# A four-layer graph network on one core: the tail of each layer in parts, and the spread of the head scalars inside the pick

## The edit

Three things are changed; the arithmetic on each element stays the same.

**The tail of a layer in parts.** The parts are now 0 to 14, 14 to 28, 28 to 40 and 40 to 49. For each part DVE does h + x (`convolved`), then the sum with the hidden product of the part before it (`hidden`), then the first rmsnorm of the part and the second rmsnorm of the part before it. PE transposes and multiplies by parts (`tail_of_layer`), and the transposes and scalars of the next layer follow by parts too, into bank 5 in place of bank 0. The input x for the residual behind layer 3 is loaded into a tile of its own (xin) ahead of layer 3's tail.

**The spread of the heads inside the pick.** SP issues heads_in between the one-hot loads of chunk 39 and 40 (MID = 40). DVE does the first scan behind its maximum of chunk 39, the scan of the carries behind chunk 41 and the last scan behind chunk 43; PE's two small transposes stand behind chunks 41 and 43. Layer 0 keeps the old order.

**Half of the gathers behind the next scatters.** Of the 74 gathers of records (and of weights) 37 stay where they were, and 37 follow scatter_heads of the next layer.

```diff
-PARTS = [(0, 12), (12, 24), (24, 36), (36, NB)]
+PARTS = [(0, 14), (14, 28), (28, 40), (40, NB)]
+MID = 40
...
 # SP
+                more_loads(1, MID // OR)
+                heads_in(k)
+                more_loads(MID // OR, NCH // OR)
...
-            sp.wait_ge(x_ready, 2 * LAYERS + 1)
-            sp.dma_start(V[:, 0:NB - 1, :], whole).then_inc(x_back, 16)
-            sp.dma_start(V[0:LAST, NB - 1, :], tail).then_inc(x_back, 16)
+            sp.wait_ge(xin_zero, 1)
+            sp.dma_start(xin[:, 0:NB - 1, :], whole).then_inc(x_back, 16)
+            sp.dma_start(xin[0:LAST, NB - 1, :], tail).then_inc(x_back, 16)
...
 # POOL
             for k in range(LAYERS):
                 scatter_heads(k)
+                if k == 1:
+                    records(NRB // 2, NRB)
+                if k == 2:
+                    weights_of_edges(NRB // 2, NRB)
                 gather_ends(k, k + 1)
                 if k == 0:
...
-                    gather_chunks(recs.bitcast(U8), rec_d, 4 * KC)
+                    records(0, NRB // 2)
                 if k == 1:
-                    gather_chunks(wrow, ew_pad.rearrange("(c e) -> c e", e=KC), KC)
+                    weights_of_edges(0, NRB // 2)
...
 # ACT
-                root(PARTS)
-                copy_xt(2 * k + 1)
-                root(ALL)
+                for g, part in enumerate(PARTS):
+                    square(*part)
+                    if g:
+                        square(*PARTS[g - 1])
+                    root(*part)
+                    if g:
+                        root(*PARTS[g - 1])
+                    copy_xt(*part)
+                    if g and k < LAYERS - 1:
+                        copy_xt(*PARTS[g - 1])
+                square(*PARTS[-1])
+                root(*PARTS[-1])
+                if k < LAYERS - 1:
+                    copy_xt(*PARTS[-1])
...
 # PE
+            def tail_of_layer(k):
+
+                done = 0
+                for g in range(len(PARTS)):
+                    if g == len(PARTS) - 1:
+                        pe.wait_ge(x_ready, 2 * k + 2)
+                    else:
+                        done += 1
+                        pe.wait_ge(part_ready, k * BY_PART + done)
+                    turn(*PARTS[g])
+                    part_products(k, g)
+                    if g:
+                        done += 1
+                    if g and k < LAYERS - 1:
+                        pe.wait_ge(part_ready, k * BY_PART + done)
+                        turn(*PARTS[g - 1])
+                        scalars(k + 1, *PARTS[g - 1])
+                if k < LAYERS - 1:
+                    pe.wait_ge(x_ready, 2 * k + 3)
+                    turn(*PARTS[-1])
+                    scalars(k + 1, *PARTS[-1])
...
+                with pe.Fori(1, MID // OR) as i:
                     for h in range(OR):
...
+                        next_chunk(i, h)
+                for h in range(2):
+                    next_chunk(MID // OR, h)
+                carry_row(2 * k)
+                for h in range(2, OR):
+                    next_chunk(MID // OR, h)
+                carry_column(2 * k)
+                with pe.Fori(MID // OR + 1, NCH // OR) as i:
+                    for h in range(OR):
+                        next_chunk(i, h)
...
 # DVE, the pick
+                with dve.Fori(0, MID // 2) as i:
+                    two_picks(i)
+                dve.wait_ge(heads_loaded, 16 * (k + 2))
+                scan_rows(zF, cont[:, :], ALU.mult, ALU.add, 0.0)
+                two_picks(MID // 2)
+                scan_carries(2 * k, rowc[:, 0, :], ALU.mult, ALU.add, 0.0)
+                two_picks(MID // 2 + 1)
+                link(scan_on(2 * k, zF, zF, cont[:, :], ALU.mult, ALU.add))
+                with dve.Fori(MID // 2 + 2, NCH // 2) as i:
+                    two_picks(i)
...
 # DVE, the tail
+                for g in range(len(PARTS)):
+                    convolved(g)
+                    if g:
+                        hidden(g - 1)
+                    rmsnorm(k, 0, *PARTS[g])
+                    if g:
+                        rmsnorm(k, 2, *PARTS[g - 1])
+                hidden(len(PARTS) - 1)
+                rmsnorm(k, 2, *PARTS[-1])
```

More of the change, by code:

```diff
@@ new lines, in part_products @@
+            def part_products(k, g):
+                lo, hi = PARTS[g]
+                if g >= 2:
+                    pe.wait_ge(part_read, k * len(PARTS) + g - 1)
+                for j in range(lo, hi):
+                    at = 2 * (g % 2) + (j - lo) // 8
+                    mm = nc.tensor.matmul(pb[at][:, (j - lo) % 8 * F:((j - lo) % 8 + 1) * F], xT[0:F + 1, j * P:(j + 1) * P], hidT[:, k, :],
+                                          start=True, stop=True)
+                mm.then_inc(part_psum, 1)
@@ L950, in _ @@
                     pick(k)
-                carries(2 * k)
+                if k == 0:
+                    carries(0)
                 carries(2 * k + 1)
@@ L963, in _ @@
             pick(LAYERS)
-            for n in range(3):
+            for n in range(1, 3):
                 carries(2 * LAYERS + n, back=int(n == 2))
```

241 lines of the change are left out of this document (134 added, 107 removed).

## The computation

```python
# stage 0, four layers; W, b, Wa, nw, nb, hW, hb, hnw, hnb are the layer's own
m = x[src] @ W.T + b
s = x[dst] @ W.T + b
logit = m @ Wa[:, :64].T + s @ Wa[:, 64:].T
a = exp(leaky_relu(logit, 0.2))
n = segment_sum(a, dst)
h = relu(x / where(n == 0, 1, n))
x = rmsnorm(h + x, nw, nb)
y = relu(x @ hW.T + hb)
x = rmsnorm(x + y, hnw, hnb)
...
# stage 1: the same kind of logit per edge (el[src] + er[dst] + rel_w[type]),
# a softmax over each node's edges, and a weighted sum of rows
```

## Where the time went without the edit

| | us |
|---|---|
| three runs | 5180.71, 5201.10, 5183.99 (median 5183.99) |
| the profiled execution | 5180.01 |
| its span, first to last instruction | 5178.2 |
| busy in it: PE / DVE / ACT / POOL | 3912.1 / 3482.6 / 2092.9 / 841.4 |
| mean granted clock of PE, as a share of 2.4 GHz | 0.864 |

### Its profile

One profiled execution on the slowest core, in us unless ns is written; L12 is line 12 of the kernel. 1 busy time (PEld: TensorE's weight loads), 2 busy tenths in 40 slices (PEclk: granted clock), 3 DMA queues, 4 the chain that ended last, 5 costly groups with the idle time before them and its releaser, 6 DMA issues.

```text
span 5178.2 us, 235843 instructions
## 1 busy us (share of the span) xinstructions
PE 3912.1 (76%) x108221; PEld 3172.1 (61%) x108221; DVE 3482.6 (67%) x4011; ACT 2092.9 (40%) x2443; POOL 841.4 (16%) x760
## 2 busy tenths in 40 slices
PE   5531863928627528888888888699899799999997
PEld 4430763917617416666666666699799666666665
DVE  5875574774845656777676676655355399999997
ACT  5101011001010017777677676466266154554543
POOL 0665727543234140000000000000000000000000
PEclk8975785957857759999999999899699689999998
DMA  6641342622404321111111111355255100000000
GB/s 162 226 131 32 98 131 58 180 78 74 132 19 121 108 53 53 59 51 53 53 57 53 51 58 51 123 176 175 81 176 177 38 11 9 11 11 11 11 11 16
DMA packets 220717, 411.08 MB, mean 79 GB/s; under 512 B 114530, under 2 KB 138980, under 8 KB 219988
## 3 DMA queue, kind: packets, MB, share of 16 engines
q1 hardware_dynamic: 195960, 389.52, 24.0%
q0 software_dynamic: 23904, 10.76, 1.0%
q10 hardware_dynamic: 184, 0.08, 0.0%
HBM read 291.44 MB, written 112.84 MB: 78 GB/s over the span
## 4 chain that ended last, share of the span: by engine, by line
PE 67%; DVE 9%; issue 8%; POOL 6%; ACT 3%; DMA 1%; SPq 0%; DVEq 0%; ACTq 0%; POOLq 0%
PE psum L1023 18%; PE psum L995 14%; PE psum L1053 12%; PE psum L836 10%; PE psum L983 4%; POOL gath L615 3%; PE psum L896 2%; PE psum L826 2%; POOL heads_d L607 2%; POOL space L621 1%; ACT space L724 1%; DVE space L1521 1%; PE psum L898 1%; PE psum L1062 1%; PE psum L819 1%
## 5 line engine op out<-in xcount | busy, mean ns | idle before, releaser
L729 ACT COPY space<-psum 128x784 f32<-128x784 f32 x1184 | 966.0, 816 | 623.3 <-PE psum L995 621.9
L995 PE MATMUL psum<-space 64*128 64x49 bf16 x56832 | 987.5, 185 | 174.1 <-issue 146.4
L995 PEld LDWEIGHTS psum<-space 64*128 64x128 bf16 x56832 | 854.4, 95 | 383.3 <-issue 275.0
L1023 PE MATMUL psum<-space,X 128*64 128x256 f32 x7252 | 1037.2, 398 | 11.4 <-issue 7.7
L1521 DVE TENSOR_TENSOR space<-space 128x2352 bf16<-128x2352 bf16 x592 | 815.6, 1378 | 0.0
L836 PE MATMUL psum<-table,space 128*128 128x56 bf16 x24300 | 665.8, 188 | 97.1 <-DVE space L1196 77.3
L1517 DVE TENSOR_TENSOR space<-space,V 128x2048 bf16<-128x2048 bf16 x592 | 721.7, 1219 | 0.0
L836 PEld LDWEIGHTS psum<-table,space 128*128 128x128 fp8e4 x24300 | 652.8, 96 | 110.1 <-issue 94.9
L1053 PE MATMUL psum<-space 128*128 128x192 bf16 x7252 | 627.7, 248 | 23.5 <-DVE space L1596 23.5
L724 ACT CAST space<-psum 128x784 uint8<-128x784 f32 x592 | 482.7, 815 | 393.4 <-PE psum L983 390.6
L1516 DVE TENSOR_TENSOR space<-space,V 128x784 bf16<-128x784 bf16 x592 | 335.6, 567 | 449.0 <-PE psum L995 431.9
(11 more groups left out here) (275 smaller groups left out, 2803.2 us busy)
## 6 DMA issues: line engine op xcount, KB each, us to landing
space<-adj_d SPq DMA_DIRECT2D x148, 784.0 KB, 4.2
space<-onehots SPq DMA_DIRECT2D x240, 432.0 KB
adj_d<-space SPq DMA_DIRECT2D x74, 784.0 KB, 3.6
onehots<-space SPq DMA_DIRECT2D x60, 432.0 KB, 3.4
space<-digit_rows SPq DMA_DIRECT2D x60, 378.0 KB
space<-cw_d SPq DMA_DIRECT2D x74, 160.0 KB, 3.3
cw_d<-space SPq DMA_DIRECT2D x4, 1184.0 KB, 13.4
heads_d<-spread,heads_at POOLq DMA_INDIRECT x280
```

Source lines behind the costliest of these rows:

```text
L729: nc.scalar.copy(A[:, h, :, b * P:(b + 1) * P].rearrange("p a (w s) -> p w a s", w=2)[:, :, :, c:c + UC], psum[:, 2 + 2 * (k % 2):4 + 2 * ...
L995: mm = nc.tensor.matmul(psum[:, 2 + 2 * (k % 2) + w, c * NB:(c + 1) * NB], ohlo[lo:hi, ring, col // 2, :, col % 2], ohw[lo:hi, ring, r, co ...
L1023: mm = nc.tensor.matmul(pb[6][half:half + F, 0:2 * P], X[:, a, :], A[:, 1 - h, a, :], start=(a < 2), stop=(a >= NB - 2))
```

## On the chip

Change in run time: -3.4%.

The changed kernel took 5019.51 us (median of 9 runs, 5002.15 to 5027.53), the kernel before beside it 5194.75 us (10 runs, 5176.21 to 5203.99): ratio 0.9662, 95% interval 0.9645 to 0.9679. The forecast was 5001 against 5184, a ratio of 0.9647. The profiled executions are 5180.01 and 5022.86 us, 157.2 us apart.

The account below looks back on a forecast made before the run. Layers of stage 0 were taken as serial, with tails where one engine works at a time. Gains of 138 (three tails), 39 (layer 3's tail) and 6 (picks) sum to 183 us: 5001 us, forecast range 4980 to 5020.

Parts of the forecast that it names:

- The tails of layers 0 to 2: Tails in parts run beside the gathers: 48.8 us less each at high clock, 42 at low, 46 taken, 138 in all.
- the branch for the low one: TensorE at clock 0.50 throughout: A(2) and A(3) slip 3 us each, last scalars 1 us; 42 us less per tail.
- A(0): Layer 1's tail: end of the first normalization of part 0, forecast at 792.3 us.
- A(1): Layer 1's tail: end of the first normalization of part 1, forecast at 812.5 us.
- A(2): Layer 1's tail: end of the first normalization of part 2, forecast at 829.6 us.
- A(3): Layer 1's tail: end of the first normalization of part 3, forecast at 845.1 us.
- VectorE sets the last two parts: In the tails, DVE and not the gathers sets the last two parts; part 3 landed at 830, begun at 836.
- The tail of layer 3: Ends 30.4 us earlier and the 9.86 us wait for x goes; 39 us less with hops of semaphores.
- The spread inside the pick: Removes 9.2 us behind the pick, adds 6.1 of stops and 1.5 of slow clock: 6 us gained in four picks.
- The moved gathers: 37 gathers behind the scatters cost nothing, up to 3 us in two picks; all 74 ahead, SP waits some 40 each.
- The gathers as the bound: Rival: DVE's two-input operations hold up every gather, four layers lose some 80 us: 5081, half held up 5020; chance 0.06.
- slow bursts and lost clock: Rival: low clock in the tails and loss in the picks, 3 x 42 + 37 - 5 = 158 us less: 5026; chance 0.12.

Follow-up runs that it names:

- e8: The changed kernel a second time, with no edit: 5027.1 us, ratio 0.9668 to the kernel before.
- e2: The kernel before with the spread inside the pick and the moved gathers, but the old serial tails: 5199.6 us, ratio 0.9977 to the kernel before.
- e1: The changed kernel with the spread of the heads put back behind the pick, tails in parts kept: 5030.8 us, ratio 0.9665 to the kernel before.
- e3: The changed kernel with all 74 gathers again ahead of the next scatters: 5088.5 us, ratio 0.9787 to the kernel before.
- e5: The changed kernel with TensorE multiplying an identity in its stops for the scans in the pick: 5046.1 us, ratio 0.9682 to the kernel before.
- e6: The changed kernel with the two long scans cut into 9 and 8 slices of one chunk each: 5019.2 us, ratio 0.9632 to the kernel before.
- e9: The changed kernel with input x loaded only behind layer 3's last update: 5045.6 us, ratio 0.9680 to the kernel before.
- e10: The changed kernel with every second product of the scalars issued twice in parts 0 to 2: 5049.9 us, ratio 0.9691 to the kernel before.
- e11: The changed kernel with TensorE's idle time in the tails filled with fp32 identity products: 5032.9 us, ratio 0.9661 to the kernel before.
- e12: The changed kernel with scans in slices and bf16 identity products filling TensorE's time in the tails: 5003.2 us, ratio 0.9635 to the kernel before.
- e4: The changed kernel with ScalarE squaring the next part ahead of its second copies: 5028.2 us, ratio 0.9674 to the kernel before.

## Afterwards

### Why the prediction was right, and where it missed

**The tails of layers 0 to 2.** Forecast 48.8 us each at the high clock, 42 at the low one, 46 taken. Measured 45.2, 38.3 and 41.0, in e8 47.0, 39.3 and 40.9. For layer 1, counted from the start of the tail, the forecast and what came (the times above, less 690.23):

| | A(0) | A(1) | A(2) | A(3) | spread copy |
|---|---|---|---|---|---|
| forecast, less 733.2 | 59.1 | 79.3 | 96.4 | 111.9 | 133.6 |
| after | 57.9 | 80.4 | 101.0 | 119.5 | 144.2 |

Parts 0 and 1 follow the gathers as forecast, to about 1 us. From A(1) to A(2) 20.6 us came in place of 17.1, from A(2) to A(3) 18.5 in place of 15.5: the 3.00 and 2.83 us for the squares, and a little more. The last step is 24.7 in place of 21.7: TensorE came 1.0 us late to the last part, and scalars and products were slower. So the step that missed is the choice of 46 between two clocks that were both seen; the branch for the low one, with its 3 us for the squares in parts 2 and 3, was right in mechanism, and it is what happened. Against its value of 42 layer 0 gained 3 us more, layer 1 nearly 4 less and layer 2 one less; measured against the old tails of e2 each gain would be 1.5 to 3.1 us larger.

The trace of the kernel before had pointed to the low clock in a row that the forecast did not use, the scalars at the end of the tail of layer 1, fp32 products without a gap at a mean granted clock of 0.55:

```profile
894.00:915.00 21.00, 21.00 (x110) 21.00 (x110) 0.00 (x0) 1.02 (x1) 15.82 (x18) 0.55 0.10 27
```

That the clock is the cause has witnesses that nobody arranged. In e1 the same code of layer 0 ran with TensorE at the higher clock behind part 0:

```profile
480.48 3.34 PE L884 MATMUL psum<-hidT,space 65*128 65x64 f32 x28 [0.51 <-ACT space L681]
```

and VectorE's waits for the squares of parts 2 and 3 were these:

```profile
488.02 0.95 DVE L1362 TENSOR_REDUCE small<-space 128x12 f32<-128x768 f32 x1 [0.53 <-ACT space L706]
...
504.91 0.75 DVE L1362 TENSOR_REDUCE small<-space 128x9 f32<-128x576 f32 x1 [0.31 <-ACT space L706]
```

3.34 us in place of 6.24, 0.53 and 0.31 in place of 3.00 and 2.83, and the tail took 131.2 us where the changed kernel took 137.0 and 135.2: 51.0 us gained, over the 48.8 of the fast branch. The changed kernel itself met the higher clock in e8, layer 0, for part 1 alone:

```profile
478.66 3.46 PE L885 MATMUL psum<-hidT,space 65*128 65x64 f32 x28 [0.51 <-ACT space L682]
...
486.37 0.95 DVE L1373 TENSOR_REDUCE small<-space 128x12 f32<-128x768 f32 x1 [0.69 <-ACT space L707]
```

Eight profiles have this order on ScalarE and no filling in the tails (the changed kernel, e1, e3, e5, e6, e8, e9, e10), so 24 tails of layers 0 to 2. In the 20 in which the products of part 1 took 6.23 or 6.24 us, part 2 waited 2.90 to 3.00 us for its square; in the four in which they took 3.34 to 4.10 us, it waited 0.53 to 1.30 us. Part 3 waited 2.74 to 2.98 us in the 23 tails whose products of part 2 took 5.38 or 5.39 us, and 0.31 us in the one in which they took 2.89. e11's layer 0 shows part of the same. e11 and e12, made to bring it about in all layers, did not, so what a lasting high clock would give in the tails stays unmeasured.

**"VectorE sets the last two parts."** Half right. Both are begun without idle time, but e10 puts TensorE almost level with VectorE there, and e4, which made VectorE earlier in parts 2 and 3, had it wait for TensorE's products instead.

**The tail of layer 3.** Forecast 39 us, measured 40.2. The x wait has its proof in e9, 10.68 us. From the start of the tail to the addition of x 128.2 us were forecast (1514.6 less 1386.4), 127.9 measured. No copies of second transposes stand in ScalarE's order here, and up to the addition of x no wait for squares above 1.02 us appears, though the products of part 1 took 6.24 us here too.

**The spread inside the pick.** Forecast 6 us gained in four, between -5 and +12. The pair of profiles says 5.3 lost; six executions with the spread inside and whole scans (the changed kernel twice, e2, e4, e9, e10) sum to 591.5 us on the mean, e11 has 590.5, and the two with it behind (before, e1) 590.4. So it is worth nothing that can be told. The term that was mis-sized is the clock loss. The forecast charged one slow stretch, 1.5 us a pick; the first profile has 2.56 us in pick 1 and two such stretches in each of the others, the two chunks behind the first scan taking 5.87, 5.87 and 5.71 us in place of 4.36. In e8 the first scan cost its clock in one pick of four. The late one-hot loads were set at nothing because the scan's stop should hide them, and that is nearly so: they came ahead of it and made it shorter, for loads and first stop together are 3.1, 2.7, 2.7 and 2.7 us in the four picks, against a forecast stop of 2.9.

**The moved gathers.** Scatters stayed at 1.24 us and the sync engine did not stand at heads_in, as forecast. In the first profile picks 1 and 2 are 2 to 3 us longer than 3 and 4, in e8 they are not, so the bound of 0 to 3 us per pick holds and nothing finer is shown. The warning of 40 us per pick with all gathers ahead was real: TensorE stood 35 us.

**The gathers as the bound.** This rival did not strike: 69.9 us from the first to the end of the last, where it was 70.3, and the forecast had charged a delay of 1.5 us per normalization. Only single gathers are longer, up to 1.82 us beside VectorE's products. But its premise, twice the work of VectorE beside the gathers, did not come about either (36.1 us for 31.6), so what twice the work would do is not shown. The Trainium skill, SBUF — State Buffer, section "SBUF: two separate sides", has the shared port pair held for a whole instruction, by a VectorE operation with two SBUF inputs only against a GpSimd operation that reads SBUF. Single gathers of 1.60 and 1.82 us in place of 0.94 fit that, but 49 of them together lost nothing that can be seen. "About 40 us from the last landing to the spread copy" missed as well: 53 us lie between the end of the last gather on GpSimd and the copy (an estimate from its landing is 52, if that comes 1.4 us later as before), for the gathers end earlier and VectorE's chain later than I had them.

**The sum.** 138, 39 and 6 were forecast. The first profile gives 124.5, 40.2 and -5.3, and 2.2 us more in code that nobody changed: 157.2. The rival "slow bursts and lost clock" had 158 for this, and its mechanism is the one that the traces show. By the medians the gain is larger, 3.38% or 175 us. The forecast's ratio of 0.9647 lies just inside the interval, the rival's (5026 to 5184) would be 0.9695 and lies outside. So the total sides with the forecast and the stages with the rival, and that the total came so near is in part luck. One pair of profiles is a weak measure here: nine executions of the changed kernel lie 25 us apart, and with e8's stages the same sum is 127.2, 42.8 and 1.4, together 171 us.

### What to carry to other kernels

When a serial tail is cut into parts, add up each engine's work per part at the clock that its short bursts get, and follow the in-order queues of the helpers: here the next part's square stood behind copies that waited for TensorE. An operation moved into a pipeline with a lead of two buffers has to be cut into pieces shorter than that lead; whole, the scans gained nothing, in slices the four picks were 15 us shorter. Where a load is moved into the middle of a queue, ask what has to have landed by then: 37 gathers in the wrong place cost 31 us a pick.

### What the runs showed of the hardware

- The granted clock stood at 0.50 through 14.00 us in which TensorE was busy without a gap with fp32 products (e11), and was above it while bf16 ones ran in the same place: 180 in 6.07 us (e12).
- An fp32 product stands in the trace as two matmuls, each of 0.215 us in the filling of e11 and 0.22 us in the products of a part at the low clock.
- The same code in the same place may meet either clock: the products of 14 blocks took 3.34 us in one execution and 6.24 in another, and the tail of layer 0 was 131.2 and 137.0 us long.
- Straight code of TensorE has gaps of 0.5 to 1 us about every 127 matmuls (e5), while a loop over the same chunks ran 972 products in 26.11 us in the changed kernel, two chunks per 4.35 us. Gaps of 0.60 to 0.67 us behind 126 and 127 matmuls stand at the start of pick 4 in the changed kernel too.
